# Non-local attention that weighs g itself and applies Ww once a unit, in place of weighing the product of g and Ww

## The chip, the cores and the metric

The kernel runs on the eight cores of one Trainium2 chip, each on its own half of one of four images, as one launch. The metric is device time in microseconds (us) of the slowest core. TensorE is PE in the profile (PEld its weight loads), VectorE is DVE, ScalarE is ACT, GpSimd is POOL, SyncE is SP.

## The reference, cut to what matters

`x` has the shape (4, 128, 48, 48). A non-local block comes first, then a deformable 3x3 convolution; the change touches the first alone.

```python
g_x   = maxpool2x2(conv1x1(x, Wg, bg)).reshape(B, 64, 576)
phi_x = maxpool2x2(conv1x1(x, Wp, bp)).reshape(B, 64, 576)
theta_x = conv1x1(x, Wt, bt).reshape(B, 64, 2304)
f = einsum('bcn,bcm->bnm', theta_x, phi_x)
a = softmax(f, axis=-1)
y = einsum('bnm,bcm->bcn', a, g_x)            # 64 channels, 2304 queries
x = batchnorm_train(conv1x1(y, Ww, bw)) + x   # mean and variance over all four images
x = deformable_conv3x3(x); x = relu(batchnorm_eval(x))
```

The batch norm needs the statistics of the whole batch. So every core computes the attention of all four images and keeps only its own image's result.

## The kernel before

**Tiling.** The 2304 queries of an image are 6 units of 384 (`UN`), a unit is 3 tiles of 128 queries, and so there are 24 units and 72 tiles (`TILES`), 18 to an image (`TPI`). The 576 keys are four blocks of 128 (`FULL`) and a last half block of 64, which stands twice, on both halves of the partitions, so that its low part can lie below its high part (`MK` = 5 blocks). The five turned key blocks of a tile lie in two PSUM banks, blocks 0 and 1 in the first, 2 to 4 in the second (`KEY_PARTS`). In images 0 to 2 each of the two has one bank (`turned_bank`); in the last image three banks go round.

**One tile n, engine by engine.** PE computes the scores three tiles ahead (`scores`, L493: 4 products of two parts), DVE takes the row maximum (`row_max`, L1027), ACT the exponential and its sum (`exp`, L798), DVE the reciprocal (`invert`, L1035), POOL the scaling (`normalize`, L1272). PE turns the five key blocks of tile n into PSUM (`turn`, L501); ACT copies them out, rounded, as `e_hi` (`high_parts`, L810, two copies), and DVE subtracts that from the fp32 value and gets `e_lo` (`low_parts`, L1045, two subtractions). `bank_left` makes PE wait for `low_done` of the tile before, bank by bank, ahead of the first block that it turns into a bank.

**Weighing, one unit behind.** `weigh` (L566) adds up 14 products (`TERMS`) of 384 columns in the Y bank: the high and low parts of `gw` = g^T Ww^T by `e_hi`, and the high part of `gw` by `e_lo`, in single-pass fp32r. A third of the terms goes with each of three tiles (5, 5 and 4), partly between the turned blocks. The sum is at once W_y of the unit: `copy_wy` (ACT, L821) stores it for the six units of the core's own image, and `unit_stats` (DVE, L1054) takes its batch-norm statistics. For those six, `unit_stats` waits for `copy_wy`.

**Side jobs.** `side_job` gives each of the first 14 tiles of an image one job for the next image: 6 of `phi_g`, 6 of `theta` (3 products each, `project_parts`, L432 to L434; ACT L764 and DVE L975 take theta on) and 2 of `out` (`project_out`, L473 and L476), which multiply g by Ww, in plain fp32, and leave `gw_hi` to ACT (L749) and `gw_lo` to DVE (L984, L988). Image 0's own `out` jobs stand ahead of the loop. In the last image no job is left.

**Order.** Every engine's queue is written out by hand. The parts that matter here are PE's loop over n (scores of n + 3, terms and turned blocks mixed, then the side job), ACT's (exp of n + 2, `copy_wy`, `high_parts`, the job's part) and DVE's:

```python
for n in range(TILES):
    low_parts(n - 1); low_beside(n - 1)
    u = n // NCH - 2 if n % NCH == 0 else -1
    if u >= UPI: unit_stats(u)
    row_max(n + 3); invert(n + 2)
    if 0 <= u < UPI: unit_stats(u)
```

After tile 71, PE finishes unit 22 and then unit 23 in two parts (256 and 128 columns). The batch-norm chain, the patch table, the offsets, the gathers and the convolution follow; the change doesn't touch them.

Of the kernel before, what the change touches and what calls it, by code (L numbers as in the profile page):

```python
# [29 lines left out]
F32 = mybir.dt.float32  # L30
# [9 lines left out]
CI = 64  # L40
# [4 lines left out]
CH = 128  # L45
# [28 lines left out]
SIDE_JOBS = [("phi_g", u) for u in range(UPI)] + [("theta", u) for u in range(UPI)] + [("out", 0), ("out", 1)]  # L74
# [32 lines left out]
def deformable_nonlocal(nc, x, w_0, w_off, w_conv, base_in, out):  # L107
    ctx = ExitStack()
    with ctx:
# [33 lines left out]
        with ExitStack() as att:  # L143
# [8 lines left out]
            gw_hi = sb("gw_hi", [CH, B, MK, C], F32R, scope=att)  # L152
            gw_lo = sb("gw_lo", [CH, B, MK - 1, C], F32R, scope=att)
            e_sb = sb("e_sb", [CH, 4, M], scope=att)

            e_hi = sb("e_hi", [CH, 2, MK, UN], F32R, scope=att)
            e_lo = sb("e_lo", [CH, 2, MK, UN], F32R, scope=att)
# [59 lines left out]
        gw_done = sem("gw_done")  # L217
        gw_high = sem("gw_high")
        gw_ready = sem("gw_ready")
# [10 lines left out]
        low_done = [sem(f"low_done{part}") for part in range(2)]  # L230
        y_done = sem("y_done")
        wy_ready = sem("wy_ready")
# [40 lines left out]
        def gw_products(b, i):  # L273

            k0, k1 = KEY_PARTS[i]
            return side((k1 - k0) * C, Y_BANK if (b, i) == (0, 1) else SIDE_BANK)

# [9 lines left out]
        def attended(u):  # L287

            return ps[:, Y_BANK if u < UNITS - 1 else F_BANK[TILES % 2], 0:UN]

        def side_job(n):

            b, t = n // TPI + 1, n % TPI
            if n < 0 or b == B or t >= len(SIDE_JOBS):
                return None, 0, 0
            kind, i = SIDE_JOBS[t]
            return kind, (i if kind == "out" else UPI * b + i), b
# [111 lines left out]
        def _(pe):  # L409
            pe.wait_ge(w0_loaded, 16)  # L410

            def project_phi_g(u):
# [10 lines left out]
                else:  # L423
                    pe.wait_ge(gw_ready, 1 if u == UPI else len(KEY_PARTS) * (u // UPI))
# [33 lines left out]
            def project_out(b, i):  # L458


                if i == 0:
                    pe.wait_ge(pg_ready, b + 1)
                    if b:
                        pe.wait_ge(theta_ready, UPI * (b + 1))
                    else:
                        pe.wait_ge(phi_split, 2)
                elif b:
                    pe.wait_ge(gw_ready, len(KEY_PARTS) * b + i)
                k0, k1 = KEY_PARTS[i]
                for k in range(k0, k1):  # L470
                    at = gw_products(b, i)[:, (k - k0) * C:(k - k0 + 1) * C]
                    if k < FULL:
# [911 lines left out]
```

## Time and profile before

| what | value |
|---|---|
| median of the 3 runs shown | 357.7 us (346.56, 357.7 and 360.86) |
| time of the profiled execution | 344.32 us |
| its span on the slowest core (core 4) | 342.5 us |
| spans of the eight cores | 338.8 to 342.5 us |
| PE busy, DVE, ACT, POOL over the span | 76%, 79%, 55%, 52% |
| attention, first turned block to last weighing product | 24.56 to about 194.6 us |

The profile is one execution, and its times count from the span's start on core 4. A matmul's record runs on to the modelled end of its pipeline, so that records of a dense sequence overlap; what a product costs the sequence is read from start to start. A plain fp32 product stands as two records, an fp32r product as one, a turned block as one.

### The profile page before, as it was taken

What the parts mean: (1) busy time and instruction counts of PE and PEld (TensorE: products, weight loads), DVE (VectorE), ACT (ScalarE), POOL (GpSimd) and SP (SyncE); (2) the same over time, 40 slices, a digit from 0 to 9 for tenths busy, and PEclk for the clock granted to TensorE, in tenths of its full rate; (3) what the DMA queues carried; (4) which work ended last, traced back from release to release, by engine and by line L of the source; (5) the groups of instructions that cost most, each with busy time, mean ns of one, the idle gap of its engine ahead of it and who ended that gap; (6) DMA issues with size and microseconds to landing.
All of it is one profiled execution on the core that took longest, in us unless ns stands there. A gap on an engine that the chain in (4) does not pass through costs nothing.

```text
span 342.5 us, 4935 instructions; the slowest of 8 cores (338.8 to 342.5 us)
## 1 busy us (share of the span) xinstructions
PE 261.4 (76%) x1521; PEld 213.5 (62%) x1521; DVE 271.7 (79%) x580; ACT 189.6 (55%) x474; POOL 179.7 (52%) x184
## 2 busy tenths in 40 slices
PE   1899999999999999999999998934312652127556
PEld 0467988999888998889998866313101331114356
DVE  0579999899998999999999566867998556856864
ACT  1378799877897768878888472011122223322454
POOL 5246257432365332234344022877878787877870
PEclk9999999999999999999999999985555686557878
DMA  7446010000100001000000034567565656566571
GB/s 182 131 141 230 2 34 2 3 0 4 34 0 2 0 3 26 12 0 2 1 3 0 2 135 166 176 181 191 152 182 151 170 168 189 174 187 178 168 222 57
DMA packets 10113, 31.34 MB, mean 92 GB/s; under 512 B 1719, under 2 KB 2664, under 8 KB 10088
## 3 DMA queue, kind: packets, MB, share of 16 engines
q0 software_dynamic: 6480, 21.24, 21.4%
q1 hardware_dynamic: 3608, 9.80, 9.3%
q8 instruction: 12, 0.20, 0.2%
q14 instruction: 13, 0.11, 0.1%
HBM read 27.02 MB, written 3.13 MB: 88 GB/s over the span
## 4 chain that ended last, share of the span: by engine, by line
PE 44%; POOL 28%; issue 10%; DVE 9%; DMA 4%; ACT 4%; POOLq 0%; SPq 0%; DVEq 0%; ACTq 0%
POOL patch L1321 28%; PE ps L566 15%; PE ps L501 9%; PE ps L493 9%; DMA x_own<-in_x 2%; DVE e_lo L1045 2%; PE ps L432 2%; PE ps L627 2%; DVE nmax L1027 2%; PE ps L473 1%; PE ps L419 1%; PE ps L434 1%; PE ps L433 1%; DVE theta L975 1%; DMA patch<-patch_table,idx 1%
## 5 line engine op out<-in xcount | busy, mean ns | idle before, releaser
L1321 POOL DMA_INDIRECT patch<-patch_table,idx x81 | 97.4, 1202 | 33.6 <-issue 24.4
L1272 POOL TENSOR_SCALAR a_sb<-e_sb,rden 128x640 f32<-128x640 f32 x72 | 58.0, 806 | 90.6 <-DVE rden L1035 90.5
L810 ACT ACTIVATE e_hi<-ps 128x256 fp32r<-128x256 f32 (+1 forms) x144 | 60.2, 438 | 24.5 <-PE ps L501 21.4
L1045 DVE TENSOR_TENSOR e_lo<-ps,e_hi 128x256 fp32r<-128x256 f32 (+1 forms) x144 | 65.7, 482 | 6.6 <-ACT e_hi L810 4.8
L501 PE MATMUL ps<-w,a_sb 128*128 128x128 f32 x360 | 67.4, 274 | 0.5 <-DVE e_lo L1045 0.4
L677 PE MATMUL ps<-w,samp 128*128 128x128 f32 x81 | 22.1, 401 | 59.7 <-DVE samp L1239 59.6
L1226 DVE TENSOR_TENSOR patch<-patch,wts 128x512 f32<-128x512 f32 (+2 forms) x29 | 39.2, 1351 | 24.6 <-DMA patch<-patch_table,idx 24.6
L677 PEld LDWEIGHTS ps<-w,samp 128*128 128x128 f32 x81 | 13.8, 199 | 68.7 <-DVE samp L1239 68.0
L1027 DVE TENSOR_REDUCE nmax<-ps 128x1 f32<-128x576 f32 x72 | 53.9, 749 | 0.9 <-PE ps L493 0.4
L798 ACT ACTIVATE e_sb<-ps,nmax 128x576 f32<-128x576 f32 x72 | 53.2, 739 | 2.5 <-DVE nmax L1027 2.4
L493 PE MATMUL ps<-phi,theta 128*128 128x288 f32 x288 | 53.1, 306 | 0.3 <-DVE theta L975 0.2
L898 ACT ACTIVATE patch<-patch,wts 128x128 f32<-128x128 f32 x64 | 20.4, 390 | 59.0 <-DMA patch<-patch_table,idx 59.0
L501 PEld LDWEIGHTS ps<-w,a_sb 128*128 128x128 f32 x360 | 45.9, 140 | 5.9 <-issue 2.9
L566 PE MATMUL ps<-e_hi,gw_hi 128*128 128x384 f32 (+2 forms) x125 | 45.5, 367 | 1.2 <-DVE stats L1054 1.1
L493 PEld LDWEIGHTS ps<-phi,theta 128*128 128x128 f32 x288 | 43.0, 188 | 2.5 <-DVE theta L975 0.8
L566 PE MATMUL ps<-e_hi,gw_lo 128*128 128x384 f32 (+2 forms) x100 | 35.0, 353 | 0.0
L686 PE MATMUL ps<-cols,wd 128*128 128x128 f32 (+1 forms) x90 | 27.6, 456 | 6.5 <-ACT cols L909 6.5
L566 PE MATMUL ps<-e_lo,gw_hi 128*128 128x384 f32 (+2 forms) x125 | 31.2, 349 | 0.0
L1234 DVE TENSOR_TENSOR sides<-patch 128x1024 f32<-128x1024 f32 (+2 forms) x29 | 26.2, 903 | 4.8 <-ACT patch L898 1.5
L1278 POOL TENSOR_TENSOR x_lo<-x_rest,x_hi 128x384 fp32r<-128x384 f32 x18 | 18.1, 1005 | 16.7 <-ACT x_hi L780 16.4
L566 PEld LDWEIGHTS ps<-e_hi,gw_hi 128*128 128x128 f32 x125 | 23.5, 188 | 3.5 <-ACT e_hi L810 1.3
L686 PEld LDWEIGHTS ps<-cols,wd 128*128 128x128 f32 x90 | 17.6, 252 | 12.7 <-issue 6.7
(108 smaller groups left out, 374.5 us busy)
## 6 DMA issues: line engine op xcount, KB each, us to landing
x_rest<-in_x SPq DMA_DIRECT2D x6, 576.0 KB, 9.4
patch<-patch_table,idx POOLq DMA_INDIRECT x81, 3.8
patch_table<-stage SPq DMA_DIRECT2D x3, 384.0 KB, 2.5
patch_table<-stage SPq DMA_DIRECT2D x2, 512.0 KB, 2.7
phi<-phi SPq DMA_DIRECT2D x3, 288.0 KB, 3.0
x_own<-in_x SPq DMA_DIRECT2D x1, 576.0 KB, 9.0
wd<-in_w_conv SPq DMA_DIRECT2D x1, 576.0 KB, 9.0
x_own<-in_x SPq DMA_DIRECT2D x1, 384.0 KB, 7.3
```

Of the source, the lines that this page charges most:

```text
L493: return pe.matmul(ps[:, F_BANK[n % 2] + h, 0:MH], theta[:, u, c * CH:(c + 1) * CH], phi[:, u // UPI, part, h * MH:(h + 1) * MH], start=(p ...
L501: return pe.transpose(ps[:, turned_bank(n, part), col:col + CH], a_sb[:, n % 4, at:at + CH], ident)
L566: mm = pe.matmul(attended(u)[:, c0 * CH:c1 * CH], w[:, u // UPI, k, :], e[:, u % 2, k, c0 * CH:c1 * CH], start=(i == 0), stop=(i == len(TE ...
L677: tr = pe.transpose(ps[:, col_bank(n, i), (k - k0) * CH:(k - k0 + 1) * CH], samp[:, n % NCH, k, :], ident)
L686: mm = pe.matmul(ps[:, bank, span], wd[:, k, :], cols[:, u % 2, k, span], start=(k == 0), stop=(k == KK - 1))
L798: act.activation(e_sb[:, n % 4, :].rearrange("p (h m) -> p h m", h=2), ps[:, F_BANK[n % 2]:F_BANK[n % 2] + 2, 0:MH], ACT.Exp, bias=nmax[:, ...
L810: act.activation(e_hi[:, u % 2, k0:k1, span], ps[:, turned_bank(n, part), 0:(k1 - k0) * CH].rearrange("p (k n) -> p k n", n=CH), ACT.Copy) ...
L1027: dve.tensor_reduce(nmax[:, n % 4:n % 4 + 1], ps[:, F_BANK[n % 2]:F_BANK[n % 2] + 2, 0:MH], AX.XY, ALU.max, negate=True).then_inc(nmax_rea ...
L1045: dve.tensor_tensor(e_lo[:, u % 2, k0:k1, span], ps[:, turned_bank(n, part), 0:(k1 - k0) * CH].rearrange("p (k n) -> p k n", n=CH), e_hi[: ...
L1226: dve.tensor_tensor(products, products, wts[:, t0:t0 + 4 * taps].unsqueeze(2).to_broadcast([CH, 4 * taps, C]), ALU.mult)\
L1272: pool.tensor_scalar(a_sb[:, n % 4, :].rearrange("p (h m) -> p h m", h=2), with_twin(e_sb[:, n % 4, :]), rden[:, n % 4:n % 4 + 1], 0.0, AL ...
L1321: pool.indirect_dma_start(patch[:, n % NCH, k].rearrange("p j o -> p (j o)"), None, patches, bass.IndirectOffsetOnAxis(ap=idx[:, n * KK + ...
```

## The change

`gw` goes. g itself is turned (`turn_g`, one side job in place of two) and kept: its key blocks 0 and 1 in plain fp32 (`g_full`), the others as high and low part side by side in 64 + 64 columns (`g_parts`). A unit then takes one step in plain fp32 with two products, block 0 to the output's partitions 0 to 63 and block 1 to 64 to 127, and five fp32r products over all 128. The two halves of the sum are added by Ww, which stands twice in `ww`: ACT copies the sum to SBUF (`copy_y`), and PE multiplies it by `ww` in plain fp32 (`mix`). W_y is then in the same bank as before. ACT copies key blocks 0 and 1 without rounding (`e_full`); DVE has no low part of them to make, and a subtraction of half the partitions for the last block. `unit_stats` moves behind `row_max` and `invert` for all units and waits for `mix`; `copy_wy` moves behind `high_parts` and the job's part. The last unit's two parts get a bank each.

```diff
-SIDE_JOBS = [...] + [("out", 0), ("out", 1)]
+SIDE_JOBS = [...] + [("turn_g", 0)]
...
+        def y_parts(u):
+            return ((0, NCH),) if u < UNITS - 1 else ((0, NCH - 1), (NCH - 1, NCH))
...
-            def project_out(b, i):
...
+            def turn_g(b):
+                pe.wait_ge(pg_ready, b + 1)
+                if b:
+                    pe.wait_ge(theta_ready, UPI * (b + 1))
+                else:
+                    pe.wait_ge(phi_split, 2)
+                for k in range(FULL):
+                    pe.transpose(turned_g()[:, k, :], pg[CI:C, b, FULL_AT[k]:FULL_AT[k] + CH], ident[CI:C, CI:C])
+                for p0 in (0, HALF):
+                    mm = pe.matmul(turned_g()[p0:p0 + HALF, FULL, :], pg[CI:C, b, HALF_AT:HALF_AT + HALF],
+                                   ident[CI:C, CI:C], start=True, stop=True)
+                mm.then_inc(g_turned, 1)
...
-                        pe.wait_ge(low_done[p], m + 1)
+                        pe.wait_ge(low_done if p else high_done[0], m + 1)
...
-            TERMS = [(k, w, e_hi) for k in range(FULL) for w in (gw_hi, gw_lo)] + [(FULL, gw_hi, e_hi)] \
-                + [(k, gw_hi, e_lo) for k in range(MK)]
-            LOWS = FULL * 2 + 1
+            TERMS = 6
+            TERM_SPLIT = ((0, 2), (2, TERMS), (TERMS, TERMS))
+            LOWS = 3
+
+            def term(u, i, c0, c1):
+                b, at, span = u // UPI, attended(u, c0)[:, c0 * CH:c1 * CH], slice(c0 * CH, c1 * CH)
+                if i == 0:
+                    for k in range(2):
+                        mm = pe.matmul(at[k * CI:(k + 1) * CI], g_full[:, b, k, :], e_full[:, u % 2, k, span],
+                                       start=True, stop=False)
+                else:
+                    k, e = ((0, e_hi), (1, e_hi), (0, e_lo), (1, e_lo), (MK - 3, e_hi))[i - 1]
+                    mm = pe.matmul(at, g_parts[:, b, k].rearrange("p h o -> p (h o)"), e[:, u % 2, k, span],
+                                   start=False, stop=(i == TERMS - 1))
+                return mm
...
+            def mix(u):
+                for i, (c0, c1) in enumerate(y_parts(u)):
+                    pe.wait_ge(y_copied, u + 1 + i)
+                    pe.matmul(mixed(u)[:, c0 * CH:c1 * CH], ww, y_sb[:, c0 * CH:c1 * CH], start=True, stop=True)\
+                        .then_inc(wy_done, 1)
...
-            project_out(0, 0)
+            turn_g(0)
             scores(2)
-            project_out(0, 1)
...
-                t0, t1 = (c * third, min(len(TERMS), (c + 1) * third)) if u >= 0 else (0, 0)
-                first = min(t1, t0 + (FIRST_TERMS if c < NCH - 1 else third))
-                weigh(u, t0, first)
+                t0, t1 = TERM_SPLIT[c] if u >= 0 else (0, 0)
+                late = MK - 1 - (t1 - t0)
                 for k in range(MK):
                     turn_key_block(n, k)
-                    weigh(u, min(t1, first + k), min(t1, first + k + 1))
+                    weigh(u, min(t1, max(t0, t0 + k - late - 1)), min(t1, max(t0, t0 + k - late)))
                 if n == 0:
                     scores(3)
+                if u >= 0 and c == NCH - 1:
+                    mix(u)
                 project_beside(n)
-            weigh(UNITS - 2, (NCH - 1) * third, len(TERMS))
-            weigh(UNITS - 1, 0, len(TERMS), 0, NCH - 1)
-            weigh(UNITS - 1, 0, len(TERMS), NCH - 1)
+            mix(UNITS - 2)
+            for part in y_parts(UNITS - 1):
+                weigh(UNITS - 1, 0, TERMS, *part)
+            mix(UNITS - 1)
...
+            def copy_y(u):
+                for i, (c0, c1) in enumerate(y_parts(u)):
+                    act.wait_ge(y_done, u + 1 + i)
+                    if u and i == 0:
+                        act.wait_ge(wy_done, u)
+                    act.activation(y_sb[:, c0 * CH:c1 * CH], attended(u, c0)[:, c0 * CH:c1 * CH], ACT.Copy).then_inc(y_copied, 1)
...
-                if n % NCH == 0 and 2 <= n // NCH <= UPI + 1:
-                    copy_wy(n // NCH - 2)
+                if n % NCH == 0 and n // NCH >= 2:
+                    copy_y(n // NCH - 2)
                 high_parts(n)
...
                 high_beside(n)
+                if n % NCH == 0 and 2 <= n // NCH <= UPI + 1:
+                    copy_wy(n // NCH - 2)
...
+            copy_y(UNITS - 2)
             preload(ACT.Sqrt, 1)
+            copy_y(UNITS - 1)
...
+                turned = ps[:, turned_bank(n, 1), 0:(MK - 2) * CH]
+                low_half = e_hi[HALF:CH, u % 2, MK - 3, span]
+                dve.wait_ge(high_done[1], n + 1)
+                dve.tensor_tensor(e_lo[:, u % 2, :, span], turned[:, 0:2 * CH].rearrange("p (k n) -> p k n", n=CH),
+                                  e_hi[:, u % 2, 0:2, span].bitcast(F32), ALU.subtract)
+                dve.tensor_tensor(low_half, turned[HALF:CH, 2 * CH:3 * CH], low_half.bitcast(F32), ALU.subtract)\
+                    .then_inc(low_done, 1)
 
             def unit_stats(u):
-                dve.wait_ge(y_done, u + 1)
+                dve.wait_ge(wy_done, u + len(y_parts(u)))
                 if u < UPI:
                     dve.wait_ge(wy_ready, u + 1)
-                dve.bn_stats(stats[:, u, :], attended(u)).then_inc(stat_done, 1)
+                dve.bn_stats(stats[:, u, :], mixed(u)).then_inc(stat_done, 1)
...
-                if u >= UPI:
-                    unit_stats(u)
                 if n + 3 < TILES:
                     row_max(n + 3)
                 if n + 2 < TILES:
                     invert(n + 2)
-                if 0 <= u < UPI:
+                if u >= 0:
                     unit_stats(u)
```

## Rows read from the trace of the kernel before

**Rows 1.** Page, the chain that ended last, share of the span by line.

```profile
POOL patch L1321 28%; PE ps L566 15%; PE ps L501 9%; PE ps L493 9%; DMA x_own<-in_x 2%; DVE e_lo L1045 2%; PE ps L432 2%; PE ps L627 2%; DVE nmax L1027 2%; PE ps L473 1%; PE ps L419 1%; PE ps L434 1%; PE ps L433 1%; DVE theta L975 1%; DMA patch<-patch_table,idx 1%
```

**Rows 2.** Busy PE, PEld, DVE, ACT, POOL, clock, DMA: images 0 to 3, image 2's theta.

```profile
24.56:69.47 44.91, 43.49 (x287) 39.13 (x286) 41.89 (x97) 38.46 (x96) 23.00 (x27) 1.00 0.19 61
69.47:114.11 44.64, 44.28 (x295) 40.60 (x294) 41.69 (x96) 36.31 (x92) 20.46 (x24) 1.00 0.04 8
114.11:158.41 44.30, 43.97 (x295) 40.59 (x294) 41.59 (x96) 33.46 (x83) 14.50 (x18) 1.00 0.04 8
158.41:190.00 31.59, 31.10 (x224) 29.91 (x222) 28.55 (x72) 25.43 (x66) 12.92 (x16) 1.00 0.00 1
128.63:144.62 15.99, 15.86 (x102) 14.11 (x101) 15.46 (x34) 13.17 (x30) 4.83 (x6) 1.00 0.09 20
```

**Rows 3.** Timeline of one unit in the last image (start, length in us).

```profile
163.41 0.86 PE L566 MATMUL ps<-e_lo,gw_hi 128*128 128x384 f32 x4
164.11 0.71 PE L501 MATMUL ps<-w,a_sb 128*128 128x128 f32 x5
164.58 0.77 PE L493 MATMUL ps<-phi,theta 128*128 128x288 f32 x4
165.19 0.33 PE L566 MATMUL ps<-e_hi,gw_hi 128*128 128x384 f32 x1
...
168.34 0.94 ACT L810 ACTIVATE e_hi<-ps 128x256 fp32r<-128x256 f32 x2 [0.31 <-PE ps L501]
...
169.12 0.86 PE L566 MATMUL ps<-e_lo,gw_hi 128*128 128x384 f32 x4
```

**Rows 4.** Timeline of PE around an `out` job (L473, L476).

```profile
103.73 0.71 PE L473 MATMUL ps<-w,pg 64*128 64x128 f32 x4
104.37 0.43 PE L476 MATMUL ps<-w,pg 64*64 64x128 f32 x4
104.73 0.40 PE L493 MATMUL ps<-phi,theta 128*128 128x288 f32 x1
```

**Rows 5.** Groups by line and shape: count, busy us, mean ns.

```profile
L610 PE MATMUL ps<-x_own,w 128*128 128x512 f32 x10 | 4.5, 597 | 0.0
L1045 DVE TENSOR_TENSOR e_lo<-ps,e_hi 128x384 fp32r<-128x384 f32 x72 | 39.7, 552 | 1.7 <-ACT e_hi L810 0.4
L1045 DVE TENSOR_TENSOR e_lo<-ps,e_hi 128x256 fp32r<-128x256 f32 x72 | 29.7, 412 | 4.9 <-ACT e_hi L810 4.4
L810 ACT ACTIVATE e_hi<-ps 128x384 fp32r<-128x384 f32 x72 | 35.4, 492 | 3.0 <-PE ps L501 0.2
L764 ACT ACTIVATE theta<-ps,w 128x384 fp32r<-128x384 f32 x24 | 14.0, 582 | 4.4 <-PE ps L450 2.2 <-PE ps L434 1.7
L1054 DVE BATCH_NORM_STATS2 stats<-ps 128x6 f32<-128x384 f32 x24 | 13.5, 562 | 4.3 <-PE ps L566 2.7 <-ACT xp L821 0.4
```

**Rows 6.** Timeline of the attention's end.

```profile
190.43 0.94 PE L566 MATMUL ps<-e_lo,gw_hi 128*128 128x384 f32 x4
...
194.39 4.51 PE L610 MATMUL ps<-x_own,w 128*128 128x512 f32 x10
194.59 0.57 DVE L1054 BATCH_NORM_STATS2 stats<-ps 128x6 f32<-128x384 f32 x1 [2.32 <-PE ps L566]
```

**Rows 7.** Busy time in short stretches of the job of rows 4, L476 alone (PE, PEld).

```profile
104.36:104.38 0.02, 0.01 (x2) 0.01 (x2) 1.00 0.00 0
104.38:104.50 0.12, 0.12 (x2) 0.12 (x4) 1.00 0.00 0
104.50:104.54 0.04, 0.04 (x4) 0.04 (x3) 1.00 0.00 0
```

**Rows 8.** Timeline of the attention's start: image 0's second `out` job.

```profile
23.56 0.71 PE L473 MATMUL ps<-w,pg 64*128 64x128 f32 x4
24.20 0.43 PE L476 MATMUL ps<-w,pg 64*64 64x128 f32 x4
24.56 0.77 PE L501 MATMUL ps<-w,a_sb 128*128 128x128 f32 x5
```

More of the change, by code:

```diff
@@ L71 @@
 TPI = UPI * NCH
-SIDE_JOBS = [("phi_g", u) for u in range(UPI)] + [("theta", u) for u in range(UPI)] + [("out", 0), ("out", 1)]
+SIDE_JOBS = [("phi_g", u) for u in range(UPI)] + [("theta", u) for u in range(UPI)] + [("turn_g", 0)]
 KEY_PARTS = ((0, 2), (2, FULL + 1))
@@ L229, in deformable_nonlocal @@
         high_done = [sem(f"high_done{part}") for part in range(2)]
-        low_done = [sem(f"low_done{part}") for part in range(2)]
+        low_done = sem("low_done")
         y_done = sem("y_done")
+        y_copied = sem("y_copied")
+        wy_done = sem("wy_done")
         wy_ready = sem("wy_ready")
@@ L296, in side_job @@
             kind, i = SIDE_JOBS[t]
-            return kind, (i if kind == "out" else UPI * b + i), b
+            return kind, (i if kind == "turn_g" else UPI * b + i), b
         def x_unit_at(n):
@@ L456, in project_theta @@
                 project_parts(u, 1).then_inc(theta_done, 1)
-            def project_out(b, i):
[L461 to L472, printed above, removed]
-                        mm = pe.matmul(at, pg[CI:C, b, FULL_AT[k]:FULL_AT[k] + CH], ww[CI:C, :], start=True, stop=True)
-                    else:
-                        for p0 in (0, HALF):
-                            mm = pe.matmul(at[p0:p0 + HALF], pg[CI:C, b, HALF_AT:HALF_AT + HALF], ww[CI:C, :],
-                                           start=True, stop=True)
-                mm.then_inc(gw_done, 1)
+            def turn_g(b):
[10 more added lines that the diff above has]
+                mm.then_inc(g_turned, 1)
             def project_beside(n):
@@ L486, in project_beside @@
                     project_theta(i)
-                elif kind == "out":
-                    project_out(b, i)
+                elif kind == "turn_g":
+                    turn_g(b)
             def score(n, h, part):
@@ L561, in weigh @@
                 for i in range(lo, hi):
-                    k, w, e = TERMS[i]
                     if i == LOWS:
-                        for part in range(2):
-                            pe.wait_ge(low_done[part], NCH * u + c1)
-                    mm = pe.matmul(attended(u)[:, c0 * CH:c1 * CH], w[:, u // UPI, k, :],
-                                   e[:, u % 2, k, c0 * CH:c1 * CH], start=(i == 0), stop=(i == len(TERMS) - 1))
-                if lo < hi == len(TERMS) and c1 == NCH:
-                    mm.then_inc(y_done, 1)
+                        pe.wait_ge(low_done, NCH * u + c1)
+                    mm = term(u, i, c0, c1)
+                if lo < hi == TERMS:
+                    mm.then_inc(y_done, 1)
+            def mix(u):
[3 more added lines that the diff above has]
+                        .then_inc(wy_done, 1)
             for u in range(UPI):
@@ L582, in _ @@
             scores(1)
-            project_out(0, 0)
+            turn_g(0)
             scores(2)
-            project_out(0, 1)
-            third = -(-len(TERMS) // NCH)
             for n in range(TILES):
@@ L788, in high_beside @@
                         phi_high(b)
-                elif kind == "out":
-                    gw_high_part(b, i)
+                elif kind == "turn_g":
+                    g_high_part(b)
             def exp(n):
@@ L1012, in low_beside @@
                         phi_low(b)
-                elif kind == "out":
-                    gw_low_part(b, i)
+                elif kind == "turn_g":
+                    g_low_part(b)
             for u in range(UPI):
```

78 lines of the change are left out of this document (32 added, 46 removed).

## The prediction

> **What bounds the kernel now.** I read the chain that ended last first: it runs through TensorE's lines of the attention and then through the gathers [rows 1]. The gathers start behind the batch norm and the change leaves them alone, so what it moves is the end of the attention, one for one. Then the busy times by stretch: in the four images TensorE's records are busy for 97 to 99% of the stretch at a granted clock of 1.00, the full 2.4 GHz of the two levels, while VectorE stands at 41.59 of 44.30 in image 2, and in the theta tiles at 15.46 of 15.99 [rows 2]. The reader is to see two limits close together. Third, the timeline of one unit in the last image, where no side job disturbs: four weighing products take 0.70 from start to start (0.174 each), five turned blocks 0.47, four scores 0.61 [rows 3]. So 14 x 0.174 + 3 x 1.08 = 5.68 for a unit, and the trace has 5.71 (163.41 to 169.12): there TensorE is dense. For images 0 to 2, six such units are 34.3, twelve projections of three products 6.3, the two `out` jobs 1.6 (1.00 for the second from its start to the next score, 0.6 for the first, which lacks L476 [rows 4]), in all 42.1. The stretches are 44.9, 44.6 and 44.3 [rows 2]: 2.8, 2.5 and 2.2 of each image are waits.
>
> **The change part by part.** *TensorE in a unit.* Fourteen products become five of 0.174, one pair in plain fp32 and `mix`. Five plain fp32 products of 512 columns take 4.51, ten records; less the last one's 0.60 that is 0.434 a record [rows 5, 6], hence 0.326 for 384 columns and 0.65 for a product. `mix` is 0.65. For the pair the nearest row is L476, two plain fp32 products on 64 + 64 output partitions: two records run within the first 0.02, and four at 104.50 to 104.54 [rows 7]. The halves run side by side, so that a pair costs one product, 0.65. Those two use 64 contracting rows, the new ones 128, which no row shows; if they ran one after the other, it would be 0.65 more. I take side by side. Then the switch to halves and back: the last L473 starts at about 104.17 (103.73 + 0.71, less its own 0.27) and streams 0.11 (0.434 x 128 / 512), yet L476 starts at 104.37; its second pair starts at about 104.53, streams until 104.64, and the next score starts at 104.73 [rows 4, 7]. That is 0.09 idle each way, and a weight load that nothing hides, 0.05 for 64 columns (0.16 between the two pairs, less 0.11) and twice that for 128: 0.34 a unit, at the least nothing. Unit after: 5 x 0.174 + 0.99 + 0.65 + 3.24 = 5.75, 0.07 more than 5.68. What looked like eight products saved is used up by two at a quarter of the speed and a switch.
>
> The Trainium skill, "TensorE: Matmul & The Clock Gate", Part 3 (What overlaps and what doesn't), says that weight loads overlap products in flight only where the row groups differ. In the short stretch of 0.12 in which two products run, four loads of the same 64 rows are seen [rows 7], so this trace disagrees. By the rule the pair's second load and that of `mix` would stand free, an estimated 0.16 a unit from the loads above, 3.8 over 24, and the time 354, inside the forecast's own range; as the trace is against it, I leave it there.
>
> *Side job.* `turn_g` is four blocks of 0.11, two small products and three switches, about 0.95 against 1.6: 0.65 less an image. Between nothing and the full 1.6.
>
> *VectorE.* The subtractions were 0.41 + 0.55 a tile; they become 0.41 and one of 128 columns, 0.27 by the slope of the two [rows 5]: 0.28 x 72 = 20 less. TensorE is the limit, so this pays only out of the waits above.
>
> *ScalarE.* `copy_y` adds one copy of 384 columns, 0.49 [rows 5], to each of 24 units, 11.8. ScalarE is busy for 38.46 of 44.91 in image 0 [rows 2], and it idled 0.31 for a turned block before L810 [rows 3], where the copy mostly fits. I take 0.5 lost in each of images 0 and 1, between nothing and 0.49 for each of their 12 units.
>
> *The wait on VectorE.* `unit_stats(u)` now waits for `mix(u)`, which TensorE issues behind the turned blocks of tile n = 3(u + 2). Behind it on VectorE stand the subtractions of that same tile, and for these TensorE waits before it turns the third block of tile n + 1. Count from the start of tile n's last turned block. `mix` runs from 0.11 to 0.76 and ends, with its record's tail, at 0.93. The statistics take 0.56 [rows 5], to 1.52, the subtractions (overlapping, 0.6) to 2.12. TensorE wants the third block at 0.76 + 0.52 + 0.22 = 1.50, or 2.02 with a projection between: a stall of 0.65 or 0.1. For units 0 to 5 it is worse, since the statistics wait for `copy_wy`, which on ScalarE now stands behind the side job's part. With theta (tiles 6 and 9): projection done at 1.44, theta copy 0.58, `copy_wy` of the same form 0.58 [rows 5], 2.6; statistics 3.2, subtractions 3.8, stall 1.75. With `turn_g` (tile 12) 1.5, with no job (15) 1.25, with phi_g (18 and 21) 0.7 and 0.9. In the last image the three banks take the wait away.
>
> *Start and end.* The second `out` job ahead of image 0's first turned block goes, 1.00 from 23.56 to 24.56 [rows 8], and the first gets longer by 0.3: 0.7 less. At the end, from 190.43 to the last statistics at 194.59 it is 4.16 now [rows 6]. After, from the same point: e_hi to 0.8, `copy_y(22)` to 1.3, `mix(22)` to 1.95, first part of unit 23 (pair 0.43 and switches 0.34, five products of 0.12) to 3.3, second part 1.3 with its tail to 4.6, copy of 128 columns 0.3, `mix` 0.45: 5.4. That is 1.2 more.
>
> *Sum.* Images 0 to 2: 42.1 + 6 x 0.07 - 0.65 = 41.85 of work. Image 0: stalls 1.75 x 2 + 1.5 + 1.25 = 6.25, and 0.5: 48.6, 3.7 more than now. Image 1: 0.7 + 0.9 + 3 x 0.1 + 0.65, and 0.5: 44.9, 0.3 more. Image 2: 5 x 0.1 + 0.65, and 0.3 that stays of the old waits: 43.3, 1.0 less. Last image 5.7 units x 0.07 = 0.4 more. With start and end: 3.7 + 0.3 - 1.0 + 0.4 - 0.7 + 1.2 = 3.9 more. Against the profiled execution that is 344.3 + 3.9 = 348.2. The runs shown lie 2.2 to 16.5 above that execution, their median 13.4; I refer to the lowest, 346.6, and get 350.
>
> **The rivals.** *The halves run one after the other* (slower). For it: 128 rows are not shown. Against: the 64-row pair. Price 0.65 x 24 = 15.6, 366. *ScalarE becomes the limit* (slower). `copy_y` stands ahead of tile n's `e_hi`; where ScalarE comes to it later than 0.31 before the turned block, the whole copy delays `e_hi`, the subtractions and the next third block. It decides from the point where ScalarE's busy share reaches TensorE's pace, and 38.46 + 2.9 of 44.91 is near that. 18 units x 0.49 = 8.8, less the 1.0 already counted: 358. Against: in the last image it has 6 of 31.6 free. *VectorE's relief is what counts* (faster). If the statistics come in time (ScalarE and VectorE run further ahead than I count), no stall is left: 41.85 x 3 = 125.6 against 133.9, 8.3 less, with start, end and last image 7.4 less, 339. For it: VectorE at 97% in the theta tiles. If the switch is hidden too, another 8.
>
> **How the numbers follow.** Forecast 0.54 (345 to 354 by itself), halves in turn 0.12, ScalarE 0.15, relief 0.19. The range 338 to 362 takes in relief, forecast and ScalarE, and leaves out the halves in turn and the ends of the others. A measurement of this kernel can tell about 2%, 7 us, from no change: faster is the relief, 0.19; slower is the two slower cases, 0.27; the rest 0.54.
>
> **What would show it.** In the changed profile: the two records of a pair 0.01 apart and 0.33 before the next two (side by side), or 0.65 apart; 0.2 between the last turned block's stream and the pair; a unit in the last image near 5.75; third turned blocks waiting for `e_lo`, 1 to 2 in tiles 7, 10, 13 and 16, near 0.1 in image 2; VectorE idle ahead of the statistics until `mix` ends; the last statistics 5.4 behind the last turned block. The forecast is wrong if image 0 gets shorter, or if the unit without side job differs from 5.75 by more than 0.3.

## The result, and the profile after

The change makes the kernel slower: 375.3 us median (373.33 to 376.25, 4 runs), a ratio of 1.0812 to the kernel before, 95% interval 1.0752 to 1.0873. The ratio takes the runs of the kernel before at 346.56 and 347.68; those at 357.7 and 360.86 are of a slower state, in which the cores of a die show a lower granted clock. The forecast was 350. The profiled execution took 375.3 us, its span on core 7 is 373.5.

The images, in the windows that answer to [rows 2] (busy PE, PEld, DVE, ACT, POOL, clock, DMA):

```profile
23.42:77.50 54.08, 43.28 (x263) 33.09 (x264) 39.24 (x94) 38.05 (x99) 22.73 (x27) 1.00 0.16 44
77.50:128.41 50.91, 44.72 (x275) 34.27 (x273) 39.86 (x94) 37.12 (x96) 20.42 (x25) 1.00 0.03 7
128.41:176.99 48.58, 44.71 (x275) 34.27 (x273) 39.81 (x94) 33.72 (x87) 14.41 (x19) 1.00 0.03 7
176.99:213.95 36.96, 33.44 (x212) 25.41 (x211) 29.34 (x72) 27.34 (x73) 13.20 (x17) 1.00 0.01 1
```

Before, these lasted 44.91, 44.64, 44.30 and (to the last turned block) 31.99. In images 0 to 2 TensorE's busy time moved by 0.7 at most; what they gained in length is nearly all idle time: 10.8 of 54.08 in image 0, 1.4 before. In the last image, read to its last turned block, the records take 33.44 for 31.50, and 3.5 is idle for 0.5. No engine became the bound: DVE's busy time fell, and ACT's stands at 38.05 of 54.08. Where no engine is full and the stretch is longer, the engines wait for each other, so the next view is the list of waits over the attention (total us, times, longest; POOL's wait for the reciprocals, 107.1 and before 89.5, heads it and is left out, as are those marked by dots):

```profile
ACT e_hi L829 <- PE ps L505: 35.0, 40, 1.9
PEld ps L505 <- DVE e_hi L1071: 26.7, 40, 1.9
DVE e_lo L1069 <- ACT e_hi L829: 22.2, 36, 1.3
PE ps L505 <- DVE e_hi L1071: 17.3, 29, 1.7
...
DVE stats L1079 <- ACT xp L848: 8.2, 6, 2.2
...
PE ps L589 <- ACT y_sb L839: 5.4, 10, 1.0
DVE stats L1079 <- PE ps L589: 5.0, 12, 1.1
```

The first four rows are one ring: PE turns key blocks (L505), ACT copies them out (L829), DVE subtracts (L1069, then L1071), and PE turns the third block of the next tile, the first of that bank, into the bank that this frees (the weight load and the product of that block both wait for it). Before, ACT's copies waited 21.4 in all (35.0 and, for `e_full`, 5.7 now), the subtractions 4.8, and TensorE 0.4 where it now waits 17.3.

The places that the prediction named, first tile 6 of image 0 (timeline):

```profile
41.21 0.58 ACT L783 ACTIVATE theta<-ps,w 128x384 fp32r<-128x384 f32 x1 [0.73 <-PE ps L445]
41.69 0.57 ACT L848 ACTIVATE xp<-ps,w 128x384 f32<-128x384 f32 x1
42.37 0.56 DVE L1079 BATCH_NORM_STATS2 stats<-ps 128x6 f32<-128x384 f32 x1 [1.14 <-ACT xp L848]
42.85 0.41 DVE L1069 TENSOR_TENSOR e_lo<-ps,e_hi 128x256 fp32r<-128x256 f32 x1
43.27 0.29 DVE L1071 TENSOR_TENSOR e_hi<-ps,e_hi 64x128 fp32r<-64x128 f32 x1
43.62 0.44 PE L505 MATMUL ps<-w,a_sb 128*128 128x128 f32 x2 [1.70 <-DVE e_hi L1071]
```

Side job, `copy_wy`, statistics, subtractions, third block: the chain of the forecast, 1.70 long where it said 1.75. Then image 2, a tile whose stall it did not name: no statistics stand in it, yet the third block waits.

```profile
152.64 0.38 PE L505 MATMUL ps<-w,a_sb 128*128 128x128 f32 x2
152.79 0.41 DVE L1069 TENSOR_TENSOR e_lo<-ps,e_hi 128x256 fp32r<-128x256 f32 x1
153.21 0.29 DVE L1071 TENSOR_TENSOR e_hi<-ps,e_hi 64x128 fp32r<-64x128 f32 x1
153.56 0.55 PE L505 MATMUL ps<-w,a_sb 128*128 128x128 f32 x3 [0.54 <-DVE e_hi L1071]
```

And one unit of the last image, which answers to [rows 3]:

```profile
179.95 0.87 PE L557 MATMUL ps<-e_full,g_full 128*64 128x384 f32 x4
...
180.75 0.33 PE L505 MATMUL ps<-w,a_sb 128*128 128x128 f32 x1
...
182.91 0.49 ACT L829 ACTIVATE e_hi<-ps 128x384 fp32r<-128x384 f32 x1 [0.31 <-PE ps L505]
...
183.29 0.74 ACT L817 ACTIVATE e_sb<-ps,nmax 128x576 f32<-128x576 f32 x1
183.41 0.71 PE L505 MATMUL ps<-w,a_sb 128*128 128x128 f32 x5
...
183.92 0.20 ACT L817 ACTIVATION_READ_ACCUMULATOR e_sb<-ps,nmax 128x1 f32 x1
...
184.01 0.49 ACT L839 ACTIVATE y_sb<-ps 128x384 f32<-128x384 f32 x1
...
184.55 0.91 PE L589 MATMUL ps<-y_sb,w 128*128 128x384 f32 x2 [0.44 <-ACT y_sb L839]
```

The pair costs 0.80 from its start to the next block. But ACT takes the late `e_hi` and the exponential of tile n + 2 ahead of the copy, and `mix` waits for that copy, 0.44 here, with five turned blocks long issued. The next such product starts at 190.96, so that a unit of the last image runs 6.41.

Where the 24.8 us by the last statistics (219.43, before 194.59) came from, with the forecast beside it: start -1.1 (-0.7), image 0 +9.2 (+3.7), image 1 +6.3 (+0.3), image 2 +4.3 (-1.0), last image +5.0 (+0.4), end +1.3 (+1.2). The start compares core 7 with core 4; the cores of one trace differ by 2.5 there, and their medians are 23.2 before and 23.3 after, so that a gain at the start is not shown. Behind the last statistics, 1.5 more to the first gather, and 1.3 from there on (medians of the cores' stretches from first gather to end, 131.0 and 132.3, which on single cores scatter over 4 to 6 us in each of the two traces).

### The profile page after: what moved, and what is told of

The parts are those of the page before. It is cut to its first block, busy times and chain, and to the rows that moved or that the text cites. A ratio compares the mean times of both kernels' runs of the same rounds, so it can differ in the third digit from the quotient of the medians.

```text
span 373.5 us, 4768 instructions; the slowest of 8 cores (367.1 to 373.5 us)
## 1 busy us (share of the span) xinstructions
PE 262.9 (70%) x1430; PEld 186.5 (50%) x1430; DVE 264.6 (71%) x576; ACT 192.3 (51%) x495; POOL 181.5 (49%) x184
## 4 chain that ended last, share of the span: by engine, by line
PE 33%; POOL 22%; issue 14%; ACT 12%; DVE 11%; DMA 4%; another core or an unknown queue 3%; SPq 0%; DVEq 0%; POOLq 0%; ACTq 0%
POOL patch L1343 22%; PE ps L505 9%; PE ps L557 5%; PE ps L589 5%; PE ps L497 4%; PE ps L561 3%; ACT e_sb L817 3%; ACT e_hi L829 3%; DVE e_hi L1071 2%; DVE e_lo L1069 2%; DMA x_own<-in_x 2%; PE ps L648 1%; DVE nmax L1050 1%; ACT patch L928 1%
## 5 line engine op out<-in xcount | busy, mean ns | idle before, releaser
L1343 POOL DMA_INDIRECT patch<-patch_table,idx x81 | 99.5, 1228 | 32.3 <-issue 21.6
L505 PE MATMUL ps<-w,a_sb 128*128 128x128 f32 x360 | 74.9, 282 | 17.6 <-DVE e_hi L1071 17.3
L505 PEld LDWEIGHTS ps<-w,a_sb 128*128 128x128 f32 x360 | 45.1, 140 | 41.7 <-DVE e_hi L1071 26.7
L698 PE MATMUL ps<-w,samp 128*128 128x128 f32 x81 | 20.5, 375 | 60.8 <-DVE samp L1261 48.0
L829 ACT ACTIVATE e_hi<-ps 128x384 fp32r<-128x384 f32 x72 | 35.6, 494 | 36.5 <-PE ps L505 35.4
L928 ACT ACTIVATE patch<-patch,wts 128x128 f32<-128x128 f32 x64 | 20.4, 390 | 55.7 <-DMA patch<-patch_table,idx 52.2
L497 PEld LDWEIGHTS ps<-phi,theta 128*128 128x128 f32 x288 | 44.8, 188 | 4.7 <-DVE theta L1005 0.8
L1069 DVE TENSOR_TENSOR e_lo<-ps,e_hi 128x256 fp32r<-128x256 f32 x72 | 30.1, 417 | 23.4 <-ACT e_hi L829 22.8
L829 ACT ACTIVATE e_full<-ps 128x256 f32<-128x256 f32 x72 | 27.8, 386 | 6.0 <-PE ps L505 5.7
L561 PE MATMUL ps<-e_hi,g_parts 128*128 128x384 f32 (+2 forms) x75 | 30.5, 412 | 0.0
L939 ACT ACTIVATE cols<-ps 128x512 f32<-128x512 f32 (+2 forms) x29 | 12.7, 454 | 27.1 <-issue 11.1
L589 PE MATMUL ps<-y_sb,w 128*128 128x384 f32 (+2 forms) x50 | 20.9, 503 | 6.2 <-ACT y_sb L839 6.2
```

The lines of the kernel that those rows point to most:

```text
L497: return pe.matmul(ps[:, F_BANK[n % 2] + h, 0:MH], theta[:, u, c * CH:(c + 1) * CH], phi[:, u // UPI, part, h * MH:(h + 1) * MH], start=(p ...
L505: return pe.transpose(ps[:, turned_bank(n, part), col:col + CH], a_sb[:, n % 4, at:at + CH], ident)
L561: mm = pe.matmul(at, g_parts[:, b, k].rearrange("p h o -> p (h o)"), e[:, u % 2, k, span], start=False, stop=(i == TERMS - 1))
L589: pe.matmul(mixed(u)[:, c0 * CH:c1 * CH], ww, y_sb[:, c0 * CH:c1 * CH], start=True, stop=True)\
L829: act.activation(e_hi[:, u % 2, k0 - 2:k1 - 2, span] if part else e_full[:, u % 2, :, span], ps[:, turned_bank(n, part), 0:(k1 - k0) * CH] ...
L1069: dve.tensor_tensor(e_lo[:, u % 2, :, span], turned[:, 0:2 * CH].rearrange("p (k n) -> p k n", n=CH), e_hi[:, u % 2, 0:2, span].bitcast(F3 ...
```

## The experiments

All are edits of the kernel after, but for `e11_before_warm`. Lengths are read like the windows above, on a core whose granted clock was 1.00 throughout the images: first turned block to first turned block, the last image to its last turned block, the end from there to the last statistics.

| kernel | image 0 | 1 | 2 | last | end | time, us |
|---|---|---|---|---|---|---|
| before | 44.91 | 44.64 | 44.30 | 31.99 | 4.19 | 347.1 |
| after | 54.08 | 50.91 | 48.58 | 36.96 | 5.48 | 375.3 |
| e1_stats_late | 50.53 | 48.55 | 47.65 | 39.53 | 5.49 | 370.4 |
| e2_turns_first | 52.54 | 48.38 | 45.91 | 33.36 | 5.79 | 367.5 |
| e3_copy_first | 52.63 | 49.64 | 47.78 | 34.10 | 5.49 | 367.0 |
| e4_wy_early | 51.24 | 50.96 | 48.56 | 37.03 | 5.48 | 371.8 |
| e7_no_mix | 50.95 | 48.53 | 46.96 | 33.21 | 2.92 | 363.2 |
| e5_orders | 45.65 | 44.92 | 44.06 | 32.33 | 5.79 | 350.2 |
| e6_dve_copy | 46.82 | 46.28 | 45.92 | 35.32 | 6.55 | 358.0 |
| e8_nine_terms | 47.28 | 46.48 | 46.16 | 35.46 | 5.37 | 358.3 |
| e13_end_20 | 45.63 | 44.92 | 44.12 | 32.86 | 4.42 | 349.5 |

**One order at a time.** Four edits, each a reordering on one engine with no operation added or removed.

`e1_stats_late`: the statistics behind the subtractions of the same tile.

```diff
                 low_parts(n - 1)
+                if (n - 1) % NCH == 0 and (n - 1) // NCH >= 2:
+                    unit_stats((n - 1) // NCH - 2)
...
-                if u >= 0:
-                    unit_stats(u)
```

> Edit: unit_stats(u) moves behind the subtractions of the tile in which mix(u) runs, instead of ahead of them. Changed kernel: images 0 to 3 from first turned block to first turned block 54.1, 50.9, 48.6 and 37.0 us, 373 to 376 us in all. Theory A (the statistics block VectorE's queue, and the third turned block of the next tile waits for the subtractions behind them): image 0 loses 5 us or more, image 1 3, image 2 2, the last image nothing; 10 us less in all, about 364. Rival B (the ring turned blocks - e_hi - subtractions is late because turned blocks stand between terms): under 3 us less in all. Rival C (TensorE's own work, the pair and mix): nothing changes.

Images 0 to 2 lost 3.6, 2.4 and 0.9; the last image got 2.6 longer in place of 0. Moved behind the subtractions, the statistics end at 180.56 in one unit there, and the pair, which waits for the bank that they read, starts at 180.71, 0.29 late (its row names `e_full`, but of the waits ahead of the pair only the one on the statistics has moved). So the statistics' place is worth 6.8 us in images 0 to 2, and in the last image they have to stay where they were.

`e2_turns_first`: the five turned blocks first, then the terms.

```diff
-                late = MK - 1 - (t1 - t0)
                 for k in range(MK):
                     turn_key_block(n, k)
-                    weigh(u, min(t1, max(t0, t0 + k - late - 1)), min(t1, max(t0, t0 + k - late)))
+                weigh(u, t0, t1)
```

> Edit: TensorE turns all five key blocks of a tile first, then runs the terms; the work is the same. Theory A (statistics): images 0 to 2 lose under 1.5 us each. Rival B (turned blocks between the terms make e_hi and the subtractions late, which the tile after waits for): the stall at the third block of every tile n = 3m goes (0.5 us a unit, 9 us over images 0 to 2), and in the last image, where mix waits 0.6 us a unit for copy_y behind exp behind e_hi, 2 us go; 10 us less in all, about 364. Rival C (TensorE's work): nothing changes.

10.3 less in the four images (1.5, 2.5, 2.7, 3.6), the largest effect of the four: with terms between them, the last turned block comes later, and with it `e_hi`, the subtractions and the next third block. The third blocks that no statistics hold up show it: in images 1 and 2 they waited 2.4 and 2.2 in all, now 0.8 and 0.5. In the last image the exponential and the copy behind the late `e_hi` come earlier too, and `mix`'s wait falls from 2.7 to 0.4. At the end 0.3 is given back.

`e3_copy_first`: `copy_y` ahead of `exp(n + 2)` on ACT.

```diff
-                if 0 < n < TILES - 2:
-                    exp(n + 2)
                 if n % NCH == 0 and n // NCH >= 2:
                     copy_y(n // NCH - 2)
+                if 0 < n < TILES - 2:
+                    exp(n + 2)
```

> Edit: on ScalarE copy_y(u) goes ahead of exp(n + 2) instead of behind it. If mix's wait for copy_y is what the last image loses (0.6 us a unit at mix, 4 us of its 37.0), the last image comes to about 34 us and the others lose about 1 us each. If ScalarE is simply the limit there, the wait moves to the exponentials and the last image stays within 1 us of 37.0.

The last image lost 2.9, the others 1.5, 1.3 and 0.8. So `mix`'s wait in the last image goes with ACT's order alone as well as with TensorE's alone (`e2_turns_first`).

`e4_wy_early`: `copy_wy` ahead of the side job's part on ACT.

```diff
-                high_beside(n)
                 if n % NCH == 0 and 2 <= n // NCH <= UPI + 1:
                     copy_wy(n // NCH - 2)
+                high_beside(n)
```

> Edit: copy_wy(u) (six units of image 0) goes ahead of the side job's part on ScalarE, behind high_parts. Theory D (the statistics of units 0 to 5 wait for copy_wy, and that for the theta and g copies ahead of it): tiles 6, 9 and 12 lose about 1 us each, image 0 comes to about 51 us, image 1 stays within 0.3 of 50.9 (its tiles 18 and 21 have no such copy), images 2 and 3 stay. Rival (ScalarE's load, not its order): image 0 stays within 0.5 us of 54.1.

2.8 less in image 0 and nothing elsewhere, as it must be: only units 0 to 5 have that copy.

**All four.** `e5_orders` takes e2, e3, e4, and e1 in images 0 to 2 alone.

> All four orders together: the five turned blocks first and then the terms; the copy of the sum of terms ahead of the exponential; the copy of W_y ahead of the side job's part; the statistics behind the subtractions in images 0 to 2 alone (in the last image in their old place). No operation is added or taken away against the kernel after. Theory A (the 24.8 us that the attention lost are waits between engines that the order of the instructions makes; TensorE's own work is 41.85 an image and 5.75 a unit, as the prediction had it): images 0 to 2 come to 44.5 to 47 each, the last image to 33 to 33.5, the last statistics some 3 to 8 us later than before, the time 348 to 355. Rival C (ScalarE and VectorE have no room for the two copies and the late statistics in whatever order): the gains of the single runs (2.4, 2.7, 1.5, 1.0 an image on the mean) do not add up, the images stay at 47.5 or more, and the time at 360 or more.

The images came to 45.65, 44.92, 44.06 and 32.33; the ratio to the kernel before is 1.0101 (1.0016 to 1.0185), on the same operations that cost 8% in the other order. The single gains (9.4, 6.1, 4.4 and 6.5 by image) add up in images 0 to 2 (8.4, 6.0, 4.5 measured); in the last image they end at 4.6, because there TensorE is dense:

```profile
158.19:190.52 32.33, 32.18 (x210) 25.28 (x208) 28.78 (x72) 26.86 (x72) 13.17 (x17) 1.00 0.01 2
```

A unit of it runs 5.75 from `mix` to `mix`:

```profile
170.43 0.81 PE L589 MATMUL ps<-y_sb,w 128*128 128x384 f32 x2
...
176.18 0.81 PE L589 MATMUL ps<-y_sb,w 128*128 128x384 f32 x2
```

Rival C falls.

**Other engines and other work, in the same orders.** `e6_dve_copy` gives the copy to DVE:

```diff
...
-                    act.activation(y_sb[...], attended(u, c0)[...], ACT.Copy).then_inc(y_copied, 1)
...
+                    dve.tensor_copy(y_sb[...], attended(u, c0)[...]).then_inc(y_copied, 1)
...
+                if n % NCH == 0 and n // NCH >= 2:
+                    copy_y(n // NCH - 2)
```

> The same orders, but the copy of the sum of terms (384 columns) is VectorE's, right behind the subtractions of the tile before, instead of ScalarE's. Theory A (waits by order): VectorE has lost 20 us of subtractions and holds a 0.5 us copy a unit with ease; ScalarE is relieved of 11.8; the tiles with theta (3.7 to 3.9 in the kernel after, 3.0 to 3.2 where the copy goes ahead of the exponential) come to 3.0 or less, images 0 to 2 to 44 to 46, the time 2 to 5 us under the run with the copy on ScalarE. Rival C' (VectorE is the engine without room): the copy on VectorE stands ahead of the subtractions of the next tile and costs 0.3 to 0.5 a unit, 7 to 12 us more than the run with the copy on ScalarE.

Against theory A: 1.2 to 1.9 more an image, 3.0 in the last, ratio 1.0316 (1.0198 to 1.0433). Rival C' had the size (7.8 us more by the medians, where it said 7 to 12), but VectorE is not full: it is busy for 160.31 of the attention's 180.93. On DVE the copy comes behind the subtractions, too late for `mix` (1.8 in the same row of `e5_orders`):

```profile
PEld ps L589 <- DVE y_sb L1067: 8.1, 19, 1.6
```

`e8_nine_terms` gives up the plain fp32 pair (nine fp32r products, low parts of all blocks on DVE):

```diff
-            TERMS = 6
+            TERMS = 9
...
+                dve.tensor_tensor(e_lo[:, u % 2, 0:2, span], first, e_hi[:, u % 2, 0:2, span].bitcast(F32),
+                                  ALU.subtract).then_inc(low_first, 1)
...
```

> The same orders and the copy on ScalarE as in the first of this call, but without the pair in plain fp32: all key blocks as high and low side by side, nine products of 0.174 in place of five and the pair; VectorE makes the low parts of the first two blocks too (72 subtractions of 256 columns, 0.41 each, 29.5 us more work). If the pair costs 0.65 and the switch 0.34, as the prediction took it, a unit of TensorE's work is 0.29 shorter (5.46), 7 us in all: the last image 31.7 to 32. Theory A (TensorE is the limit once the waits are gone): 4 to 7 us under the first run of this call. Rival C' (VectorE's work sets the pace): no gain or slower, images 0 to 2 at 47 or more, since VectorE is again at the load that it had before plus the late statistics.

Against theory A again, and in the direction of rival C' (no gain or slower): it came to 358.3, ratio 1.0332 (1.0252 to 1.0412), with 35.46 in the last image. There third blocks wait 3.4 us in all, none in `e5_orders`. The wait stands behind `mix`, the statistics and the added subtraction of the first two blocks (L1061), whose bank is the one that the third block is turned into (three banks go round):

```profile
189.05 0.81 PE L582 MATMUL ps<-y_sb,w 128*128 128x384 f32 x2
...
190.15 0.55 DVE L1074 BATCH_NORM_STATS2 stats<-ps 128x6 f32<-128x384 f32 x1
...
190.61 0.41 DVE L1061 TENSOR_TENSOR e_lo<-ps,e_hi 128x256 fp32r<-128x256 f32 x1
...
191.07 0.55 PE L504 MATMUL ps<-w,a_sb 128*128 128x128 f32 x3 [0.47 <-DVE e_lo L1061]
```

So in these orders the pair earns its price, though not on TensorE: it takes a subtraction out of the ring. Images 0 to 2 are 1.6 to 2.1 longer than in `e5_orders`, of which 0.3 to 0.8 is more idle TensorE; the rest stays open, and an order made for nine terms was not tried.

`e7_no_mix` is the kernel after, in its own orders. It leaves out the product by Ww and the copy ahead of it:

```diff
-                if u >= 0 and c == NCH - 1:
-                    mix(u)
...
-                wy = mixed(u)
+                wy = attended(u, 0)
```

> The kernel after without the product with Ww: no copy of the sum of terms and no product behind it, W_y and the statistics read the sum of terms itself (the multiplication by Ww is left out). Priced by TensorE's work it is 24 x 0.65 = 15.6 less by the last statistics. If the chain from the terms over copy and product to statistics makes the rest of the lost time too (theory A's waits by copy and statistics), the last image comes to 32.0 to 32.8 (36.96, less 3.9 of product, less up to 0.6 x 6 of waits for the copy; the late subtractions in tiles of the third chunk stay) and images 0 to 2 to 43 to 46; if rival B's stall (turned blocks between terms) is nearly all of it, images 0 to 2 lose little more than the product: 49.5, 46.5 and 44.5.

A miss on both sides: 15.6 of work went, and images 0 to 2 got 3.1, 2.4 and 1.6 shorter, though six products alone are 3.9. In images 0 to 2 TensorE waits for the ring in the kernel after, and it waits for it longer when it has less to do: for the last subtraction (L1063 here) 8.8, 6.9 and 5.3 us, where the kernel after has 8.4, 5.1 and 3.2. In the last image the 3.75 are about the product's price.

**Behind the attention.** In the kernel after and in most variants the gathers start 17.8 to 18.8 us behind the last statistics, 16.8 to 17.0 before. `e7_no_mix`, which has fewer instructions on TensorE, keeps 16.8 to 17.0. The chain of waits of `e5_orders` has the reason in one step, the last store of the patch table, which was 2.52 long before:

```profile
209.86 4.13 DMA patch_table<-stage
```

A DMA view of 208.5 to 208.7 shows what stands in its way, a code load of 16 KB; one of 211.9 to 213.4, the end of that store, shows what is left of it then, packets that take about one engine's share of 16 (6.25%):

```profile
q8 instruction: 1, 0.02, 43.1%
q1 hardware_dynamic: 14, 0.04, 6.7%
```

In the kernel before that load comes at 210.24, 0.4 before the last store is done, and in `e7_no_mix` 19.8 to 20.6 behind the last statistics, when all stores are done. Two kernels move it by the number of TensorE's instructions ahead of it, through the filling products, which nothing reads. `e10_warm_split` (e5 with more):

```diff
-                    pe.matmul(side(4 * C), ident, x_own[:, 0:4 * C], start=True, stop=True)
+                    pe.matmul(side(64), ident, x_own[:, 0:64], start=True, stop=True)
...
-            stay_warm(5)
+            stay_warm(40)
```

> The kernel with all four orders, whose five filling products of 512 columns between the last statistics and the table (nothing reads them) are now forty of 64 columns: the same columns, 140 more instructions on TensorE. In the trace of that kernel the gathers start 18.6 us behind the last statistics, in the kernel before 17.0, and a code load of 16 KB (queue 8, one packet of 1.38 us) stands 12.3 us behind the last statistics, amid the stores of the patch table, where the kernel before has it 15.7 behind, after the stores. Theory F (the load holds up one DMA engine's part of the stores, and its place is given by the number of TensorE's instructions ahead of it): the load comes some 140 instructions earlier, before the stores, and the gathers start 16.8 to 17.1 behind the last statistics. Rival (the stores are late for another reason that the change brings, such as the tiles' places in memory or the copies of W_y): 18.0 to 18.6 stay.

The load moved to 7.7 behind the last statistics, before the stores, and the last store is short again:

```profile
213.22 2.51 DMA patch_table<-stage
```

The start of the gathers missed the expected number, 20.4 to 20.6: forty small products last 8.9, the table waits for them, and the ratio is 1.0179 (1.0094 to 1.0264). `e11_before_warm` is the kernel before with twenty products of 128 columns:

> The kernel before, with the five filling products of 512 columns as twenty of 128: 60 more instructions on TensorE, nothing else. Theory F: its code load moves from 15.5 us behind the last statistics into the stores (11.5 to 14 behind), and the gathers start 17.6 to 18.6 behind the last statistics instead of 16.8 to 17.0. Rival (another reason, in the change): 16.8 to 17.0 stay.

The load moved into the stores (11.3 to 12.3 behind the last statistics), and the gathers start 17.5 to 18.2 behind them, without anything of the change:

```profile
208.61 3.67 DMA patch_table<-stage
```

Theory F holds: the 1.5 us are where a code load falls. The Trainium skill, "Runtime: NRT & Kernel Launch", section Instruction fetch mechanics, says that an engine's code comes in blocks of 16 KiB over a DMA queue and that crossing a block is mostly hidden. The size agrees with the trace (16384 bytes a load). Hidden it is not here: with the load amid the stores the gathers start 17.8 to 18.8 behind the last statistics instead of 16.8 to 17.0.

**Another end.** `e12_end` is e10 with the first part of unit 23 ahead of `mix(22)`, and the old place of the terms in the last tile; `e13_end_20` is the same with twenty filling products of 128.

```diff
...
-            mix(UNITS - 2)
-
-            for part in y_parts(UNITS - 1):
-                weigh(UNITS - 1, 0, TERMS, *part)
+            first_part, last_part = y_parts(UNITS - 1)
+            weigh(UNITS - 1, 0, TERMS, *first_part)
+            mix(UNITS - 2)
+            weigh(UNITS - 1, 0, TERMS, *last_part)
             mix(UNITS - 1)
```

> The kernel with all orders and the split filling products, and another end: the first part of the last unit's terms goes ahead of the product with Ww of the unit before (which waits for its copy, 0.55 us of idle TensorE), and in the last tile alone the terms stand between the turned blocks again (5.48 from the last turned block to the last statistics with them between, 5.80 without). Theory: 5.80 falls by 0.3 and 0.55 to about 4.9 to 5.1, the attention ends as early as in the kernel before or up to 1 us later, and the time is within 1 us of the kernel before (345 to 348). Rival: the copy then finds ScalarE behind its table load of 1.28, and 5.5 or more stay.

The end fell to 4.43, more than expected, and the last image gave 0.53 of it back; the forty products hid it (1.0118, 1.0026 to 1.021).

> All four orders and the other end, with twenty filling products of 128 columns in place of forty of 64. The forty ran 8.9 us, until 3.7 us behind the time at which the table could start, and so hid what the moved code load gives; twenty of 128 ran 4.7 us in the kernel before (five of 512: 4.5), and the table waits for nothing of them. Theory F: the load comes 60 instructions earlier than with five products, at the first of the table's stores or before it, where the queue still has gaps; the last store lands 2.5 us behind its issue, the gathers start 17.0 to 17.5 behind the last statistics, and the time is 347 to 349, 0 to 0.7% above the kernel before. Rival: a load anywhere amid the stores costs the same, 18.0 to 18.6 stay, and the time is 349 to 350.5.

The load stands 10.0 behind the last statistics, amid the stores but early, the last store takes 3.02, and the gathers start 17.3 to 17.8 behind: between the theory and its rival. The ratio is 1.0107 (1.0054 to 1.0159). No version here beats the kernel before.

## Why the prediction was wrong

**Right.** The pair's halves run side by side, although all 128 rows contract. Windows on L557 alone (PE, PEld) show two records in the first 0.03 and the next two 0.37 on:

```profile
179.94:179.97 0.03, 0.02 (x2) 0.02 (x2) 1.00 0.00 0
179.97:180.32 0.35, 0.35 (x2) 0.18 (x4) 1.00 0.00 0
180.32:180.34 0.02, 0.02 (x4) 0.00 (x0) 1.00 0.00 0
```

From its start to the next block it takes 0.80, and it starts 0.20 behind the start of the last turned block, of which that block streams 0.11: 0.89 with the switch, where the sum had 0.99. TensorE's unit of 5.75 is the 5.75 of `e5_orders`; in the kernel after it is 6.41, beyond the 0.3 that the prediction named as a sign of being wrong. The end (5.48 for 5.4) and the stalls behind the statistics are right in size: in tiles 7, 10, 13 and 16 of image 0 they are 1.70, 1.70, 1.26 and 1.24 (for 1.75, 1.75, 1.5 and 1.25), in images 1 and 2 they add up to 2.7 and 1.2 (2.55 and 1.15). `e1_stats_late` gives back 6.8 of these 9.7.

**Step that failed first: that nothing but the statistics' wait disturbs the ring of turned blocks, `e_hi` and subtractions.** The prediction priced the new places of the terms between the turned blocks at nothing, because it counted TensorE's work and not the moment at which the last turned block is issued. `e2_turns_first` puts 10.3 us on that. In the kernel before every term of a tile stands ahead of the third block; in the kernel after the pair and two of three products that stand between the blocks come behind it, ahead of the last. The prediction also took the subtractions as "overlapping, 0.6"; they run one behind the other, 0.41 and 0.29, and both behind the second `e_hi`.

**Second: `copy_y` "mostly fits" in ACT's idle 0.31.** The 0.31 was idle ahead of `e_hi` in the old order. The copy cannot use it: it stands behind the exponential, which now starts behind the late `e_hi`, and `mix` stands behind the copy in TensorE's queue, ahead of the next scores. "In the last image the three banks take the wait away" looked at the wrong wait: there it is `mix`'s, 2.9 of the image's 5.0 by `e3_copy_first`. TensorE's waits for the copy ahead of `mix` are 1.1, 1.1, 0.5 and 2.7 by image, where the sum had 0.5, 0.5 and nothing.

**Third, a size: what the old stretches held.** The sum counted 42.1 of TensorE's work in an image of the kernel before, called the other 2.8, 2.5 and 2.2 waits and dropped all but 0.3 of them. The records say otherwise: only 1.4, 0.4 and 0.3 of these stretches is idle [rows 2], and in the kernel after the records take 43.28, 44.72 and 44.71, not 41.85. Part of that may be waits too short to show behind a record's modelled end; the runs don't separate it. With it image 0's 54.08 against 48.6 closes: 1.4 from the records, 1.9 of waits ahead of third blocks that no statistics hold up, 1.9 of idle time in the first three tiles (0.6 before), for which the sum had nothing, 0.6 at `mix`, and 0.4 less in the four stalls.

That `e5_orders` comes to 350.2, the time forecast, is chance: its image 0 takes 45.65, where the sum had 48.6.

The rivals fare no better. The halves in turn fall with the windows above, VectorE's relief with the windows of the images: its busy time fell, 41.59 to 39.81 in image 2, and the image got longer; and with the statistics out of the way, in `e5_orders`, the images take 45.65, 44.92 and 44.06, not 41.85 each. ScalarE's had the right place for the copy and the wrong reason: its busy share is 70% in image 0, and its order matters, as the same copies in `e5_orders` show. The question that was not put to the profile before: how much slack the ring has. In image 2 of the kernel before, the subtraction ends 0.06 to 1.54 us ahead of the third block that it lets go, 0.4 in the middle; in the kernel after, 0.05 to 0.19 in every tile.

What stays open: how the 4 to 6 us come about by which single cores differ behind the first gather; no kernel here was made to test it. `e5_orders` is still 0.7 slower in image 0 than the kernel before; its first three tiles hold 1.9 us of idle TensorE, 0.6 before, and why was not tried.

## What to carry to other kernels

When engines hand a buffer round a ring, work out the ring's own length, from the first producer to the release of the bank, and compare it with the period, before adding up busy times: a term put between two producers' instructions costs the ring even if the producer's engine has the time, unless it stands where that engine would wait for the ring anyway. An added copy is as late as whatever stands ahead of it in its engine's queue, so look for its place in the order before looking for its share of the engine. Where a change moves the work little and the time much, reorder alone first: here the same operations cost 8% in one order and 1% in another.

## What the runs showed of the hardware

A stall can cost twice, on some cores. In image 0 of the kernel after, core 4's TensorE stood from about 63.4 to 64.61, waiting for the subtractions, and then ran at the lower of its two levels, 1.2 GHz, for some 3.4 us (windows: busy PE, PEld, DVE, ACT, POOL, clock, DMA):

```profile
63.00:64.00 1.00, 0.36 (x4) 0.12 (x1) 0.64 (x2) 1.00 (x3) 0.25 (x1) 1.00 0.00 0
64.00:65.00 1.00, 0.39 (x2) 0.24 (x2) 0.94 (x4) 0.66 (x3) 0.75 (x1) 0.86 0.00 0
65.00:66.00 1.00, 1.00 (x6) 0.30 (x4) 0.98 (x3) 0.00 (x0) 0.00 (x0) 0.50 0.00 0
```

Such cores show 55.1 to 56.1 for image 0, the others 54.1; core 7 had the same stall, 1.26, and kept 1.00, and what decides is not shown. In the trace before none does. And a code load of one engine can delay another engine's path, as one of the store's 16 shares comes late: 1.5 us here, put there by 60 more instructions in the kernel before and taken away by 140 more in `e10_warm_split`.
